# Twelve-stage transformer on one core: four stages rebuilt as software pipelines, and every stage's loads issued during the layer norm in front of it

## The chip, the cores and the metric

The kernel runs on one core of a Trainium2 chip. The metric is the device time of one execution in microseconds (us), the median of several runs. A core has five engines that run their own instruction streams and wait for each other on semaphores: PE (TensorE, matrix multiply), DVE (VectorE), ACT (ScalarE), POOL (GpSimd) and SP (SyncE, which issues the transfers here). SBUF is the working memory, PSUM the eight banks that PE writes into.

## The reference, cut to what matters

The state `x` has 32 batches of 100 tokens with 128 features. Twelve sublayers follow each other, each in the form `x = x + f(layernorm(x))`:

```
x = x + _L0_attn_ref(_layernorm(x), ...)    # stage 0   self attention, 16 heads of 64
x = x + _L0_xattn_ref(_layernorm(x), ...)   # stage 1   cross attention over 1444 context rows
x = x + _L0_ffn_ref(_layernorm(x), ...)     # stage 2   8 gated experts of 256, the best 2 weighted
x = x + _L1_attn_ref(_layernorm(x), ...)    # stage 3
x = x + _L1_xattn_ref(_layernorm(x), ...)   # stage 4   masked
x = x + _L1_ffn_ref(_layernorm(x), ...)     # stage 5   8 experts of 512 and a shared one
x = x + _L2_attn_ref(_layernorm(x), ...)    # stage 6   16 heads of 8, bias table
x = x + _L2_xattn_ref(_layernorm(x), ...)   # stage 7
x = x + _L2_ffn_ref(_layernorm(x), ...)     # stage 8   4 of 16 attention heads chosen per batch
x = x + _L3_attn_ref(_layernorm(x), ...)    # stage 9
x = x + _L3_xattn_ref(_layernorm(x), ...)   # stage 10  self attention, cross attention, feed-forward
x = x + _L3_ffn_ref(_layernorm(x), ...)     # stage 11  ternary weights, relu squared, a low-rank term
```

In a routed feed-forward the logits `xn @ router_w` go through a softmax; the two largest of the eight weights are kept (`comb`), and the output is the sum over experts of `comb[:, e] * ffn_e(x)`. Stage 11 computes `h = x @ tern(w_fc).T + gate * (x @ v.T @ fast_b.T @ u.T)` and then `relu(h)**2 @ tern(w_proj).T`, where `tern` rounds a weight to -1, 0 or 1 times a mean.

## The kernel before, in words

The state `xT` and its normalised copy `xn` stay in SBUF, features on the 128 partitions and the 3200 tokens (`TOK`) along the free dimension. Tokens are worked on in `NG` = 8 groups of `GT` = 400 (four batches). All of it is float32 but the scores of the cross attention. The trace shows each float32 matrix product as two matmul records, so its counts are twice the program's.

A `Stage` holds buffers and semaphores; when it ends, the semaphores are cleared and all engines meet at a barrier. Each of the twelve stages begins with a `layer_norm` Stage of its own and only then opens the Stage that does the work and whose SP block issues its loads. Names carry the stage: `s5ln` is the layer norm, `s5r` the router, `s5f` the experts.

- `top2_weights` (`s2r`, `s5r`): PE computes 32 small logit products, DVE works out the weights in a chain of dependent instructions with 64 small comparisons (L243, L244), PE turns the result (L206) and ACT stores it as `combT`. Nothing runs beside it.
- `experts_ffn` (`s2f`, `s5f`): it first loads all weights. For each group of tokens it goes through the units (an expert and a 128-wide slice of its hidden layer). PE computes the gate product (L317), for gated experts the up product (L320), ACT applies the function, DVE multiplies by `up` (L374) and by the expert's weight (L379), and PE adds the second product to the output (L331). To have the weight of a token on all partitions, PE multiplies `combT` by a selector (`pick`) into PSUM once per expert and group (L314). PE's order is `project(u)`, `reduce(u - 1)`.
- `narrow_self_attention` (`s6a`): a step is four of the 16 heads of a batch, 128 steps in all. PE computes scores (L1469), DVE scales, adds the table (L1578) and takes the maximum (L1581), ACT does four exponentials (L1529), DVE inverts the sums, POOL multiplies (L1519), PE transposes (L1475), ACT copies (L1534), PE multiplies by the values (L1484). `turn` of all four steps of a batch stands in PE's order in front of the scores of the next batch.
- `diagonal_attention` (`s10s`): for each of the eight groups the same chain from projection to output, one group after the other, through single buffers.
- `dense_ffn` (`s10f`, `s11f`): two-deep buffers, `reduce` one unit behind `project`; with the low-rank term of stage 11 two small products and two ACT copies stand at the head of each group, and each hidden unit has a third product with 16 rows (L2065).
- `ternary_weights` (`s11a`, `s11b`): a chain of nine DVE instructions, a transpose and a copy, in a Stage of its own for each of the two weights. `load_columns` (`s0c`, `s10c`, `s10w`, `s11w`) is a Stage that loads and waits.

## Time and profile before

| | |
|---|---|
| median of 3 runs | 7224.13 us (7221.8 to 7235.65) |
| the profiled execution, device time | 7235.25 us |
| its span, first to last instruction | 7233.3 us |
| mean granted TensorE clock | 0.923 |
| PE busy | 6303.2 us, 87% |
| DVE, ACT, POOL busy | 4347.9, 3847.3, 1414.8 us |

The span is what the rows below add up to; 1.95 us lie around it. The granted clock is a share of full speed: 1.0 is TensorE's level of 2.4 GHz, 0.5 that of 1.2 GHz. A matmul's end in the trace is modelled, so the distance from start to start is the better measure of its cost.

### The profile page before, as it was taken

Reading aid. Unit: us, or ns where it says so; the run is one execution under the profiler, and the core shown is the slowest. Engines: PE = TensorE matmul, PEld = TensorE weight load, DVE = VectorE, ACT = ScalarE, POOL = GpSimd, SP = SyncE. Lnnn points to the kernel's source line nnn. Section 1 sums busy time; section 2 is a strip of 40 time slices with the busy share of each in tenths; the row PEclk is TensorE's granted clock in tenths of the full one; section 3 lists DMA queues with packets and bytes.
Section 4 is the critical chain, followed back from the end, with each engine's and each line's share of the span. In section 5 each row is a group of like instructions: output and inputs, shape, how many; then the busy total and the mean of one; then the engine's idle time right before and its main releaser. Section 6 shows DMA issues by size and latency. Waiting matters only on the chain. (4 is left out here: it accounts for less than half of the span.)

```text
span 7233.3 us, 187535 instructions
## 1 busy us (share of the span) xinstructions
PE 6303.2 (87%) x75053; PEld 3922.4 (54%) x75053; DVE 4347.9 (60%) x10220; ACT 3847.3 (53%) x9411; POOL 1414.8 (20%) x986
## 2 busy tenths in 40 slices
PE   7978999997999979999998899667878986999878
PEld 4554555555445546666666344334555653666652
DVE  5757888885446557777775333443445754666631
ACT  4755777774126636666665333564435752666631
POOL 1212111110002234343441000221021211222200
PEclk9998999997999979999999899668989997999996
DMA  0006666662000046565652000002430002787700
GB/s 24 2 12 179 166 172 172 167 164 57 0 4 9 1 130 163 155 169 149 170 150 66 30 0 0 7 1 100 172 83 26 1 3 90 238 244 242 238 15 9
DMA packets 288115, 683.56 MB, mean 95 GB/s; under 512 B 114682, under 2 KB 145912, under 8 KB 286544
## 3 DMA queue, kind: packets, MB, share of 16 engines
q1 hardware_dynamic: 284240, 663.88, 31.6%
q8 instruction: 567, 9.29, 0.6%
q0 software_dynamic: 3072, 8.46, 0.5%
q14 instruction: 236, 1.93, 0.1%
HBM read 413.78 MB, written 242.88 MB: 91 GB/s over the span
## 5 line engine op out<-in xcount | busy, mean ns | idle before, releaser
L996 DVE CUSTOM_DVE_ANT_0 s4x_junk<-s4x_ps_ring,s4x_maskb 100x482 f32<-100x482 f32 (+1 forms) x1536 | 929.4, 656 | 277.4 <-PE s4x_ps_ring L718 244.3
L999 DVE TENSOR_REDUCE s1x_seg_max<-s1x_ps_ring 100x1 f32<-100x482 f32 (+1 forms) x1536 | 909.6, 653 | 176.7 <-PE s1x_ps_ring L718 174.8
L882 ACT ACTIVATE s4x_p<-s4x_ps_sc 128x800 f32<-128x800 f32 x768 | 601.4, 836 | 122.1 <-PE s4x_ps_sc L771 121.0
L882 ACT ACTIVATE s1x_p<-s1x_ps_sc 128x800 f32<-128x800 f32 x768 | 599.0, 836 | 66.1 <-PE s1x_ps_sc L771 65.6
L999 DVE TENSOR_REDUCE s10x_seg_max<-s10x_ps_ring 100x1 f32<-100x482 f32 (+1 forms) x768 | 460.9, 653 | 248.0 <-PE s10x_ps_ring L718 232.5
L718 PE MATMUL s1x_ps_ring<-s1x_kst,s1x_qmax 48*100 48x482 bf16 (+1 forms) x1536 | 414.9, 402 | 47.5 <-DVE s1x_seg_max L999 19.7
L379 DVE TENSOR_TENSOR s5f_hid<-s5f_acted,s5f_ps_wt 128x400 f32<-128x400 f32 x288 | 164.0, 571 | 328.9 <-ACT s5f_acted L356 227.3
L718 PE MATMUL s4x_ps_ring<-s4x_kst,s4x_qmax 48*100 48x482 bf16 (+1 forms) x1536 | 342.0, 394 | 18.9 <-DMA s4x_kst<-k_parts 15.1
L789 PE MATMUL s4x_ps_zps<-s4x_p,s4x_v 128*32 128x100 f32 x12288 | 345.4, 252 | 3.6 <-issue 3.6
L789 PE MATMUL s1x_ps_zps<-s1x_p,s1x_v 128*32 128x100 f32 x12288 | 347.3, 254 | 0.0
L356 ACT ACTIVATE s5f_acted<-s5f_ps_gate,s5f_b 128x400 f32<-128x400 f32 x288 | 170.8, 594 | 313.0 <-PE s5f_ps_gate L317 312.5
L882 ACT ACTIVATE s10x_p<-s10x_ps_sc 128x800 f32<-128x800 f32 x384 | 299.4, 835 | 49.0 <-PE s10x_ps_sc L771 48.6
L789 PEld LDWEIGHTS s1x_ps_zps<-s1x_p,s1x_v 128*32 128x32 f32 x12288 | 261.5, 110 | 73.3 <-issue 37.6
L789 PEld LDWEIGHTS s4x_ps_zps<-s4x_p,s4x_v 128*32 128x32 f32 x12288 | 259.4, 110 | 76.9 <-issue 68.9
L1519 POOL TENSOR_TENSOR s6a_pr<-s6a_pr,s6a_inv 100x400 f32<-100x400 f32 x128 | 108.9, 852 | 948.1 <-DVE s6a_inv L1585 948.1
L771 PEld LDWEIGHTS s4x_ps_sc<-s4x_qst,s4x_kst 51*128 51x128 bf16 x6144 | 231.5, 94 | 110.1 <-issue 1.1
L718 PE MATMUL s10x_ps_ring<-s10x_kst,s10x_qmax 96*100 96x482 bf16 (+1 forms) x768 | 232.9, 391 | 63.1 <-DMA s10x_kst<-k_parts 50.8
L771 PE MATMUL s4x_ps_sc<-s4x_qst,s4x_kst 51*128 51x100 bf16 x6144 | 277.5, 204 | 0.0
L936 POOL TENSOR_TENSOR s1x_krest<-s1x_k 128x1444 f32<-128x1444 f32 x32 | 93.8, 2931 | 934.4 <-ACT s1x_k L830 934.4
L763 PE MATMUL s4x_ps_sc<-s4x_maskbT,ident_bf 64*128 64x400 bf16 x1536 | 270.9, 334 | 0.0
L763 PE MATMUL s4x_ps_sc<-s4x_maskbS,s4x_swap 64*128 64x400 bf16 x1536 | 266.6, 329 | 0.0
L1260 POOL TENSOR_TENSOR s3a_pr<-s3a_pr,s3a_inv 100x400 f32<-100x400 f32 x128 | 109.1, 853 | 804.6 <-DVE s3a_inv L1342 804.2
(678 smaller groups left out, 14267.4 us busy)
## 6 DMA issues: line engine op xcount, KB each, us to landing
k_parts<-s1x_k SPq DMA_DIRECT2D x192, 384.0 KB, 6.6
s1x_kst<-k_parts SPq DMA_DIRECT2D x256, 288.0 KB, 4.8
k_parts<-s4x_k SPq DMA_DIRECT2D x192, 384.0 KB, 6.7
s4x_kst<-k_parts SPq DMA_DIRECT2D x256, 288.0 KB, 4.7
k_parts<-s10x_k SPq DMA_DIRECT2D x192, 384.0 KB, 5.1
s10x_kst<-k_parts SPq DMA_DIRECT2D x128, 576.0 KB, 6.1
s7xa_ctx<-in_ctx SPq DMA_DIRECT2D x32, 768.0 KB, 4.4
s1x_ctx<-in_ctxT SPq DMA_DIRECT2D x32, 722.0 KB, 7.1
```

The costliest lines, as they stand in the source:

```text
L356: i = nc.scalar.activation(acted[u % 2][:, :], gate_ps[u % 2][:, 0:GT], ACT.Gelu_apprx_tanh, bias=b1_sb[:, u:u + 1])
L379: nc.vector.tensor_tensor(hid[j][:, :], src[:, :], wt_ps[e % 2][:, 0:GT], ALU.mult).then_inc(hid_ready, 1)
L718: m = nc.tensor.matmul(bank[0:S, 0:w], qmax[bj][rows(x, RQ), pair, :], kst[bj][rows(x, RQ), pair, at:at + w], start=True, stop=True)
L763: nc.tensor.matmul(dst, pick[at, :], tile, start=(y == 0), stop=False, skip_group_check=True)
L771: m = nc.tensor.matmul(sc[g % 2][:, y, slot * S:(slot + 1) * S], kst[j][rows(x, RS), pair, c * KC:(c + 1) * KC], qst[j][rows(x, RS), pair, ...
L789: m = nc.tensor.matmul(zps[32 * n:32 * n + 32, quad * S:(quad + 1) * S], v1_all[j][:, at:at + 32], tile, start=(c == 0), stop=(c == NCH - 1))
L882: nc.scalar.activation(p[g % NP][:, :, :], sc[g % 2][:, :, 0:4 * S], ACT.Exp, scale=scale).then_inc(exp_done, 1)
L936: nc.gpsimd.tensor_tensor(krest[:, :], k[:, :], kpart[0][:, 0:S2], ALU.subtract).then_inc(k_used, 1)
L996: nc.vector.tensor_tensor_reduce(junk[((3 * pair + sg) * X + x) % 2][:, 0:w], bank[0:S, 0:w], maskb[bj][:, at:at + w], 1.0, -3.0e38, ALU.a ...
L999: nc.vector.tensor_reduce(top, bank[0:S, 0:w], AX.X, ALU.max).then_inc(ring_dve, 1)
L1260: nc.gpsimd.tensor_tensor(pr[:, heads(g), :], pr[:, heads(g), :], inv[:, heads(g)].unsqueeze(2).to_broadcast([S, 4, S]), ALU.mult).then_in ...
L1519: nc.gpsimd.tensor_tensor(pr[:, heads(g), :], pr[:, heads(g), :], inv[:, heads(g)].unsqueeze(2).to_broadcast([S, 4, S]), ALU.mult).then_in ...
```

## The change

1. `layer_norm` takes lists of loads and issues them on SP at its start. All stages but stage 7 open their own Stage first, allocate what is loaded, and pass the loads to the layer norm in front: weights, biases, tables, the first three contexts and the first mask of a cross attention. `load_columns` is gone.
2. Router and experts become one Stage, `routed_experts`. One expert (the shared one in stage 5; expert 0 in stage 2, weighted afterwards by POOL) is computed for all eight groups first (`N1` units), while DVE works out the weights; the 64 small comparisons are two large ones. The weights go to DRAM and come back as copies on all 128 partitions (`wt`), so the selector products are gone. `hid` has three buffers and `reduce` is two units behind `project`.
3. `narrow_self_attention` is one sequence of 128 steps with a shift for each engine; every second transposed block is copied by DVE.
4. `diagonal_attention` runs up to five groups at once, with double buffers; POOL does the multiplication, ACT the copy of q.
5. `dense_ffn` is unrolled, three-deep, for stage 10 alone. Stage 11 has `ternary_ffn`: both ternary weights in one Stage, the low-rank term folded into the first weight once (`bu`, `vbu`), and POOL does the squaring.

The core of the diff (the same loads are passed in the same way in the other stages):

```diff
@@ -103,6 +103,12 @@
+            for landed, pairs in loads:
+                for into, s in pairs:
+                    sp.dma_start(into, s).then_inc(landed, 16)
...
+    FIRST = n_exp - 1 if n_shared else 0
+    REST = [e for e in range(n_exp) if e != FIRST]
+    UNITS = [(a, FIRST, c) for a in range(NG) for c in range(HC)] + [(NG + a, e, c) for a in range(NG) for e in REST for c in range(HC)]
+    N1, N2 = NG * HC, len(REST) * HC
+    TURNS = {6 * HC - 1: 0, 7 * HC - 1: 1, **{N1 + a * N2 + 3: a + 2 for a in range(NG - 2)}}
+    cols = 2 * n_hidden if gated else n_hidden
+    parts = [slice(n * 128, n * 128 + 128) for n in range(cols // 128)]
...
+        norm([(loaded, loads), (loaded_first, first), (loaded_rest, rest)])
...
+            for a in range(NG):
+                sp.wait_ge(stored, a + 1)
+                sp.dma_start(G["comb_dram"][a, :, :], combT[0:E, columns(a)]).then_inc(written, 16)
+                sp.wait_ge(written, 16 * (a + 1))
+                if a >= 2:
+                    sp.wait_ge(hid_ready, N2 * (a - 1))
+                    if not n_shared:
+                        sp.wait_ge(weighted, a - 1)
+                for part, landed in ((slice(0, LOW), low_in), (slice(LOW, E), high_in)):
+                    sp.dma_start(wt[a % 2][:, part, :], G["comb_dram"][a, part, :].partition_broadcast(128)).then_inc(landed[a % 2], 16)
...
+            def project(v):
+                a, e, c = UNITS[v]
+                j = v % 2
+                x = xn[:, columns(a)]
+                if v == 0:
+                    pe.wait_ge(loaded_first, 16 * len(first))
+                if v == N1:
+                    pe.wait_ge(loaded_rest, 16 * len(rest))
+                after(pe, act_done, v - 1)
...
+                m = nc.tensor.matmul(logit_ps[:, b * E:(b + 1) * E], xn[:, b * S:(b + 1) * S], w_sb[:, :], start=True, stop=True)
+            m.then_inc(logits_ready, 1)
+            for v in range(len(UNITS)):
+                project(v)
+                if v >= 2:
+                    reduce(v - 2)
+                if v in TURNS:
+                    turn(TURNS[v])
+            reduce(len(UNITS) - 2)
+            reduce(len(UNITS) - 1)
...
+            for v in range(len(UNITS)):
+                unit(v)
+                if v in EVACUATIONS:
+                    evacuate(EVACUATIONS[v])
+                if v == EXP_AT:
+                    act.wait_ge(shifted, 1)
+                    nc.scalar.activation(prob[:, :, :], logit[:, :, :], ACT.Exp).then_inc(exp_done, 1)
+                if v in TURNS:
+                    store(TURNS[v])
...
+                for v in range(N1):
+                    j = v % 2
+                    pool.wait_ge(up_copied, v + 1)
+                    after(pool, hid_used, v - 2)
+                    nc.gpsimd.tensor_tensor(hid[v % 3][:, :], acted[j][:, :], up[j][:, :], ALU.mult).then_inc(hid_first, 1)
+            for a in range(NG):
+                pool.wait_ge(evacuated, a + 1)
+                part = y[:, columns(a)]
+                if not n_shared:
+                    wait_weights(pool, a, FIRST)
+                    nc.gpsimd.tensor_tensor(part, part, wt[a % 2][:, FIRST, :], ALU.mult).then_inc(weighted, 1)
+                    pool.wait_ge(weighted, a + 1)
+                nc.gpsimd.tensor_tensor(xT[:, columns(a)], xT[:, columns(a)], part, ALU.add).then_inc(pool_added, 1)
...
+            other = prob[:, :, :].unsqueeze(2).to_broadcast([S, B, E, E])
+            own = prob[:, :, :].unsqueeze(3).to_broadcast([S, B, E, E])
+            nc.vector.tensor_tensor(pair[:, :, :, :], other, own, ALU.is_gt)
...
+                if c == 0:
+                    wait_weights(dve, a, e)
+                dve.wait_ge(hid_used, v - 2)
+                nc.vector.tensor_tensor(hid[v % 3][:, :], src[:, :], wt[a % 2][:, e, :], ALU.mult).then_inc(hid_ready, 1)
+                if a > NG and n % N2 == 2:
+                    add_out(a - NG - 1)
+            add_out(NG - 1)
 
 
 def stage_ffn0(nc, G, I):
...
+        early = [(weights_in, loads)] + [(ctx_in[b], [(ctx[b][:, :], I["ctxT"][b])]) for b in range(3)]
+        if masked:
+            mask8 = st.sb("mask8", [S, S2], U8)
+            mask8T = st.sb("mask8T", [KC, NCH, S], U8)
+            mask8S = st.sb("mask8S", [KC, NCH, S], U8)
+            swap = st.sb("swap", [128, 128], BF16)
+            loads += [(swap[64 * x:64 * x + 64, :], G["ident_bf"][64 - 64 * x:128 - 64 * x, :]) for x in range(2)]
+            early += [(mask_in, [(mask8[:, :], I["mask"][0])]),
+                      (maskT_in, [(mask8T[:, :, :], I["maskT"][0])] +
+                       [(mask8S[64 * x:64 * x + 64, :, :], I["maskT"][0, 64 - 64 * x:128 - 64 * x]) for x in range(2)])]
+        norm(early)
...
+            for s in range(-5, STEPS + 3):
+                if s % 2 and s + 5 < STEPS:
+                    scores(s + 5)
+                    scores(s + 6)
+                if 0 < s <= STEPS:
+                    turn(s - 1)
+                if s % 4 == 0 and s // 4 in BEHIND:
+                    fill(BEHIND[s // 4])
+                if s % 4 == 2 and s >= 6:
+                    values((s - 6) // 4)
+            fill(NUMBER["o", NG - 1])
...
+            for s in range(STEPS + 4):
+                if s < STEPS:
+                    softmax(s)
+                if s % 2 and 2 <= s < STEPS + 2:
+                    copy_turned(s - 2)
+                if s % 4 == 3 and s >= 7:
+                    copy_z((s - 7) // 4)
...
+            for s in range(-3, STEPS + 2):
+                if s + 3 < STEPS:
+                    lowest(s + 3)
+                if s % 2 == 0 and s >= 2:
+                    copy_turned(s - 2)
+                if 0 <= s < STEPS:
+                    invert(s)
+                if s % 4 == 2 and s // 4 in BEHIND:
+                    read(BEHIND[s // 4])
...
+            for i in range(NG + 4):
+                if i < NG:
+                    project(i)
+                if 1 <= i < NG + 1:
+                    scores(i - 1)
+                if 2 <= i < NG + 2:
+                    turn(i - 2)
+                if 3 <= i < NG + 3:
+                    values(i - 3)
+                if i >= 4:
+                    project_out(i - 4)
...
+            for i in range(NG + 4):
+                if i < NG:
+                    copy_k(i)
+                    copy_v(i)
+                if 1 <= i < NG + 1:
+                    lowest(i - 1)
+                    invert(i - 1)
+                if i >= 4:
+                    add_out(i - 4)
...
+
+            pe.wait_ge(weights_in, 16 * 6)
+            nc.tensor.matmul(lr_ps[:, :], fast_b, uT, start=True, stop=True).then_inc(lr_full, 1)
+            pe.wait_ge(lr_read, 1)
+            nc.tensor.matmul(lr_ps[:, :], v, bu[:, :], start=True, stop=True).then_inc(lr_full, 1)
+            turn(0)
+            pe.wait_ge(fcT_ready, 1)
+            project(0)
+            project(1)
+            turn(1)
+            pe.wait_ge(projT_ready, 1)
+            reduce(0)
+            for u in range(2, len(UNITS)):
+                project(u)
+                reduce(u - 1)
+            reduce(len(UNITS) - 1)
...
+        @block.gpsimd
+        def _(pool):
+            for u in range(len(UNITS)):
+                pool.wait_ge(h_read, u + 1)
+                after(pool, hid_used, u - 2)
+                nc.gpsimd.tensor_tensor(hid[u % 3][:, :], rel[u % 2][:, :], rel[u % 2][:, :], ALU.mult).then_inc(hid_ready, 1)
...
+            dve.wait_ge(weights_in, 16 * 6)
+            ternary(0, fc, 4)
+            dve.wait_ge(turned, 1)
+            dve.wait_ge(lr_read, 2)
+            nc.vector.tensor_tensor(fcT[:, :, :], turn_ps[0][:, :].rearrange("p (c n) -> p c n", c=HC), vbu[:, :, :], ALU.add).then_inc(fcT_ready, 1)
+            ternary(1, proj, 1)
```

## Rows read from the trace of the kernel before

**Rows 1.** stretches: us, busy of PE, PEld, DVE, ACT, POOL (x), PEclk, DMA

```profile
1756.40:2141.80 385.40, 334.73 (x992) 178.74 (x992) 172.31 (x343) 71.23 (x139) 0.00 (x0) 0.93 0.03 10
3957.80:4507.70 549.90, 495.92 (x1408) 250.72 (x1408) 191.75 (x378) 177.76 (x299) 0.00 (x0) 0.94 0.03 10
4532.00:4941.60 409.60, 266.47 (x1952) 154.25 (x1952) 186.13 (x420) 257.53 (x1185) 108.87 (x128) 0.61 0.01 4
5936.90:6053.50 116.60, 71.75 (x272) 49.51 (x272) 35.94 (x64) 21.76 (x81) 4.16 (x8) 0.69 0.01 3
6933.20:6990.40 57.20, 49.31 (x128) 23.86 (x128) 5.08 (x9) 19.70 (x33) 0.00 (x0) 0.94 0.03 10
7043.30:7226.60 183.30, 150.33 (x232) 53.08 (x232) 33.66 (x61) 24.70 (x48) 0.00 (x0) 0.63 0.01 4
7043.30:7064.80 21.50, 2.23 (x8) 1.43 (x8) 10.67 (x21) 0.00 (x0) 0.00 (x0) 0.55 0.10 30
4626.00:4640.00 14.00, 9.50 (x71) 6.45 (x74) 6.03 (x14) 8.19 (x38) 3.41 (x4) 0.50 0.00 1
```

**Rows 2.** waits of PE: line, releaser, total us, times, longest

```profile
PE s6a_ps_b L1475 <- POOL s6a_pr L1519: 136.2, 116, 4.2
...
PE s5r_ps_turn L206 <- DVE s5r_mx L262: 21.5, 1, 21.5
...
PE s4x_ps_sc L700 <- DMA s4x_swap<-ident_bf: 7.5, 1, 7.5
...
PE s1x_ps_sc L700 <- DMA s1x_wo<-in_L_xattn_Wo: 4.6, 1, 4.6
```

**Rows 3.** timeline, stage 9 to stage 10: start us, us, what

```profile
5908.84 0.57 DVE L1351 TENSOR_TENSOR xT<-xT,s9a_ps_o 128x400 f32<-128x400 f32 x1 [5.80 <-PE s9a_ps_o L1221]
5910.18 0.35 SPq L1631 DMA_DIRECT2D s_cols<-in_L_cols  x1
...
5912.63 0.50 PEld L111 LDWEIGHTS s10ln_ps_mean<-xT,mean_mat 128*128 128x128 f32 x2 [4.47 <-issue]
```

**Rows 4.** timeline of PE, stage 5

```profile
4208.23 0.83 PE L314 MATMUL s5f_ps_wt<-s_comb,s5f_pick 128*128 x2
4208.91 0.83 PE L317 MATMUL s5f_ps_gate<-xn,s5f_w 128*128 x2
```

**Rows 5.** groups of PE, stage 5: busy us, mean ns

```profile
L198 PE MATMUL s5r_ps_logit<-s5r_router,xn 128*100 128x8 f32 x64 | 10.8, 314 | 4.4 <-DMA s5r_router_b<-in_L_ffn_router_b 4.4
```

**Rows 6.** groups of DVE, router of stage 5

```profile
L244 DVE TENSOR_TENSOR s5r_tie<-s5r_prob 100x64 f32<-100x64 f32 x32 | 6.9, 217 | 0.0
...
L246 DVE TENSOR_TENSOR s5r_tie<-s5r_tie,s5r_earlier 100x2048 f32<-100x2048 f32 x1 | 2.3, 2292 | 0.0
```

**Rows 7.** the page, groups of instructions

```profile
L379 DVE TENSOR_TENSOR s5f_hid<-s5f_acted,s5f_ps_wt 128x400 f32<-128x400 f32 x288 | 164.0, 571 | 328.9 <-ACT s5f_acted L356 227.3
```

**Rows 8.** groups of POOL, stage 7

```profile
L2556 POOL TENSOR_TENSOR s7xb_ca<-xn,s7x_a_all 128x400 f32<-128x400 f32 x8 | 8.3, 1038 | 45.1 <-PE s7xb_ps_o L2541 26.0 <-SPq L45 19.0
```

**Rows 9.** timeline of PE, stage 6, clock 0.50

```profile
4628.47 1.67 PE L1469 MATMUL s6a_ps_b<-s6a_kT,s6a_qT 32*100 32x400 f32 x8
4630.07 1.56 PE L1484 MATMUL s6a_ps_z<-s6a_prT,s6a_v 100*32 100x100 f32 x32
...
4638.84 0.91 PE L1475 MATMUL s6a_ps_b<-ident,s6a_pr 100*100 100x100 f32 x4 [0.54 <-POOL s6a_pr L1519]
4639.68 0.99 PE L1469 MATMUL s6a_ps_b<-s6a_kT,s6a_qT 32*100 32x400 f32 x3
```

**Rows 10.** groups of ACT, stage 10, first attention

```profile
L2200 ACT ACTIVATE s10s_pr<-s10s_t,s10s_low 100x100 f32<-100x100 f32 x32 | 11.7, 366 | 62.0 <-DVE s10s_low L2224 62.0
```

**Rows 11.** timeline of PE, stage 11

```profile
7108.70 1.70 PE L2063 MATMUL s11f_ps_h<-xn,s_fcT 128*128 x2
7110.34 1.70 PE L2065 MATMUL s11f_ps_h<-s11f_t,s_uT 16*128 16x400 f32 x2
```

**Rows 12.** the page, DMA issues: KB each, us to landing

```profile
s10x_kst<-k_parts SPq DMA_DIRECT2D x128, 576.0 KB, 6.1
```

1057 lines of the change are left out of this document (500 added, 557 removed).

## The prediction

> **What bounds the kernel now.** I read the page first (PE busy 87% of the span, other engines 20 to 60%), then the names in order of time, which show twelve stages strictly one after the other. So every stage has a limit of its own, and I cut the trace into stretches at the last instruction of a layer norm and of the stage behind it [rows 1]. The first six stretches are what is rebuilt: 385.4 + 549.9 + 409.6 + 116.6 + 57.2 + 183.3 = 1702.0 us of 7233.3. Three have a high clock and a busy PE (0.93 or 0.94); three are at 0.61, 0.69 and 0.63 with no engine busy throughout. The waits of PE, summed by line, come next: in stage 6 PE waits 136.2 us for POOL's products, one step after the other [rows 2]. The same view shows one wait per stage for its first loads, 7.5 us down to 4.6 us in the six unrebuilt Stages that have one (0, 1, 3, 4, 9 and the cross attention of 10), 38.6 us together [rows 2]. The timeline and the groups by line give the cost of single instructions.
>
> **Loads.** Between stages without a load the next engine starts about 0.8 us after the last DVE instruction (it ends at 5909.41, SP issues at 5910.18) [rows 3]; with the 0.6 us of that instruction PE waits some 1.5 us at any stage change. The loads then cost 38.6 - 6 x 1.5 = 29.6 us. Two column loads, `s0c` and `s10c`, are whole Stages: 5910.18 to 5912.63, 2.45 us each [rows 3], 4.9 us. Together 34.5; the two layer norms with a gain end with an ACT copy that stays, so I take 33. A layer norm lasts over 20 us and has no transfer of its own, which covers the loads; if they were late or the ramp behind them were set by something else, these 33 us would be lost, no more. The issues go past nothing on SP, since SP is idle in a layer norm. The rest of the loads lies in the stretches.
>
> **Stages 2 and 5.** Start to start, two products of 400 columns at full clock are 0.67 us apart (4208.23, 4208.91) [rows 4]; I use 0.672. Before, stage 5 has 8 x (36 + 36 + 9 + 1) = 656 of them, 441 us; the rest is the router, the load of the weights and `reduce` waiting for DVE. After, the selectors are gone: 8 x 73 = 584, 392.4 us. Stage 2: 8 x 48 = 384, 258.0 us. With `reduce` two units behind, a hidden unit has over 2 us from its projection to its use, and needs one ACT and one DVE instruction of 0.57 to 0.6 us [rows 7]; so PE bounds. In front stand the 32 logit products, 10.8 us [rows 5]. The router's DVE chain, for which PE waited 21.5 us [rows 2], loses 64 comparisons of 0.217 us for two like the 2048-element multiplication at 2.29 [rows 6], 9 us; it runs beside the first expert, which holds PE for 32 x 1.34 = 43 us in stage 5 and 16 x 2.02 = 32 in stage 2. ACT's exponential now queues behind the second unit, which makes the chain about 7 us later but not later than the first `turn` (behind 30 us and 22 us of PE work). Turns 3.7 us, slow clock at the start 4, entry 0.9, the two ACT function switches 1, the last addition 1.5, hand-over to the weights 1: stage 5 10.8 + 392.4 + 12 = 415, **gain 135**; stage 2 with the same terms 281, **gain 104**. The weights' path is new: a write, a wait on SP, and two copies of 4 x 400 x 4 bytes x 128 = 819 KB per group. The nearest transfer from DRAM, 576 KB, lands in 6.1 us [rows 12], so a copy in 8.7 us at that rate; a group lasts 28 us or more and buffers are double, so it is hidden; behind SP's waits for them stand only the copies of later groups. Without that cover each stage would stall for the excess.
>
> **Stage 6.** Per step DVE needs (186.1 + 64 copies x 0.57 + 484 gaps x 0.04) / 128 = 1.89 us, ACT (257.5 - 64 x 0.5) / 128 = 1.76 [rows 1, 7]. PE at half clock (the last stretch, clock 0.50) [rows 1] needs: a turn 0.84 (4638.84 to 4639.68); scores 1.60 (4628.47 to 4630.07), now for two instead of four steps, so 0.80; values 1.56 / 4 = 0.39 [rows 9]; the fills of a group, 6 products of 1.63 [rows 11] and v at about 1.9, / 16 = 0.73: 2.76 us per step, about half of it at full clock. So the bound is DVE at full clock and PE at half clock. The new order does not add full-array products, and the clock was at full 22% of the time (0.61) [rows 1]; I take that share: 1 / (0.78 / 2.76 + 0.22 / 1.89) = 2.51 us. With 17 us of entry and end, 128 x 2.51 + 17 = 338, **gain 72**. Bounds: 1.89 gives 259, 2.76 gives 370. The Trainium skill (TensorE: Matmul & The Clock Gate, Part 4) says that a transpose does not count as PE-busy for the clock gate. By it the denser transposes would not raise the clock, and the stage would lie at 370 rather than 259; this trace does not separate transposes from the rest.
>
> **Stage 10, first attention.** DVE has 35.9 us [rows 1] for 8 groups, 4.5 each; q's copy and the multiplication (1.2) leave it. `lowest` and `invert` of a group stand together, so the four exponentials (1.5 us) [rows 10] lie in DVE's path: 3.3 + 1.5 + gaps 0.6 = 5.4 us per group, against PE's 4.6 at full clock and 10.7 at half. PE is 85% busy with full products, which I take for full clock. 7 + 8 x 5.4 + 14 for the last groups = 64, **gain 52**; at half clock 99.
>
> **Stage 10, feed-forward.** 64 x 0.672 = 43.0, entry, slow start and end 6.5: 49.5, **gain 8**. The load was 5 us of it.
>
> **Stage 11.** The prologue took 21.5 us [rows 1]; 5.2 of it is the load beyond a stage change, two stage changes fall, so 14.5. The loop loses the 16-row product and the low-rank pair. At half clock products are 1.63 us apart (7108.70, 7110.34) [rows 11], 0.67 at full. POOL squares now, 1.04 us [rows 8], behind 0.5 of ACT; with two hand-overs 1.85 us from projection to use, while `reduce` is one unit behind: the period T is (1.85 + 1.34) / 2 = 1.6 us, where T solves "projection, 1.85, two products, two periods later". 32 x 1.6 + 14.5 + 4 (slow start) + 1.2 = 71, **gain 112**. PE is then 84% busy, full products alone; at half clock the period is 3.26 and the gain 59. The Trainium skill (GPSIMD Engine Reference, Key points) says that POOL shares its SBUF interfaces with DVE, which slows both where DVE has two SBUF inputs; the new multiplication by `wt` is of that kind. By it the router chain of stage 2, beside POOL's sixteen products, could grow by 16 us and PE stall by 9; the sum would be 9 us higher.
>
> **The sum.** 33 + 104 + 135 + 72 + 52 + 8 + 112 = 516 us. The profiled execution lasted 7235.25 us, 11.1 over the median; 7235.25 - 516 = 6719, or, from the median of 7224.13, **6708 us**.
>
> **Rivals.**
> - The clock rises in stage 6, since PE has no more waits of 4 us: DVE bounds, 259, total 6629. Against it: what fills the gaps is transposes and short products.
> - The clock stays low in the rebuilt attention stages and in stage 11: +32 +35 +53 = 6828. For it: stage 11 stayed at 0.63 in spite of long runs without a wait [rows 1, 11]. Against it: there a third of the products had 16 rows, and stage 5 runs at 0.94. The rule of the Trainium skill on transposes, named above, speaks for it in the two attention stages.
> - The loads hide nothing, or the first expert waits for the router: +33, up to +20 more, 6741 to 6761.
> - The weights' copies are late and DVE waits in each group. At 8.7 us per copy they take 17.4 of 28 us; beyond 28 us for both the excess counts eight times in stage 2: at 40 us, +96, 6804.
> - Slower than before: the same copies, from one DRAM row to 128 partitions. The 516 us are gone when sixteen groups take 8 x 28 + 8 x 43 + 516 = 1084 us, 68 us each, 24 GB/s. The row's rate is 94 GB/s [rows 12].
>
> **Chances.** The forecast 0.50, the high clock 0.14, the low clock 0.14, loads or router 0.13, late copies 0.07, slower than before 0.01; within 0.2% (14 us), which is about what a measurement of this kernel can tell from no change, 0.01. Faster is all but 0.02. The range: 6620 holds the high clock, 6820 all but the full low-clock case and the latest copies; that leaves out 2 in 10. The likeliest case alone spans 6670 to 6750.
>
> **What would show it.** In the profile after: PE waits on loads at stage starts fall to about 1.5 us; products in the experts 0.67 us apart with no idle behind DVE, 415 and 281 us from the layer norm's end; the copies landing within 10 us; stage 6 at 2.5 us per step with DVE under 80% busy and a clock near 0.6; stage 10's attention at 64 us and stage 11 at 71 us with clocks above 0.85. The prediction is wrong if a clock goes the other way, if PE waits for `wt`, or if POOL's or DVE's instructions become longer beside each other.

## The result, and the profile after

The changed kernel takes 6631.39 us in the median of four runs (6620.92 to 6638.14), the kernel before 7225.54 us beside it (7221.8 to 7235.65): a ratio of 0.9174, with a 95% interval of 0.9158 to 0.9190. The forecast was 6708 us in a range of 6620 to 6820. The direction and the range held; the gain is 594 us where 516 were forecast. The profiled execution has a span of 6629.1 us against 7233.3, PE is busy 91% of it (before 87%), and the mean granted clock is 0.954 (before 0.923).

The rebuilt stages, cut as in [rows 1] from the last instruction of a layer norm to the last of the stage. The columns are those of [rows 1]: the stretch, its length, the busy time of PE, PEld, DVE, ACT and POOL with counts, the clock, the share of the DMA engines, GB/s. In order: stage 2, stage 5, stage 6, stage 10's first attention, its feed-forward, stage 11.

```profile
1745.70:2026.40 280.70, 274.88 (x864) 158.59 (x864) 150.28 (x245) 82.06 (x164) 42.11 (x32) 0.98 0.13 48
3827.20:4241.80 414.60, 412.54 (x1264) 233.73 (x1264) 167.96 (x282) 183.17 (x308) 9.81 (x8) 0.98 0.09 32
4264.70:4547.90 283.20, 250.29 (x1952) 143.81 (x1952) 206.02 (x484) 228.12 (x1121) 109.06 (x128) 0.73 0.01 1
5533.70:5580.80 47.10, 40.41 (x272) 31.40 (x272) 24.88 (x49) 24.32 (x89) 6.82 (x8) 1.00 0.00 1
6453.20:6499.70 46.50, 44.92 (x128) 25.02 (x128) 4.92 (x8) 19.28 (x33) 0.00 (x0) 0.96 0.00 0
6554.40:6621.80 67.40, 57.79 (x140) 25.26 (x140) 14.49 (x28) 17.76 (x35) 27.23 (x32) 0.87 0.00 0
```

Against the forecast, in us (the last row is the span's 604.2 less the others):

| term | before | forecast | after | gain forecast | gain measured |
|---|---|---|---|---|---|
| stage 2 | 385.4 | 281 | 280.7 | 104 | 104.7 |
| stage 5 | 549.9 | 415 | 414.6 | 135 | 135.3 |
| stage 6 | 409.6 | 338 | 283.2 | 72 | 126.4 |
| stage 10, first attention | 116.6 | 64 | 47.1 | 52 | 69.5 |
| stage 10, feed-forward | 57.2 | 49.5 | 46.5 | 8 | 10.7 |
| stage 11 | 183.3 | 71 | 67.4 | 112 | 115.9 |
| loads, and all other stages | | | | 33 | 41.7 |

Four terms are within 4 us. Two carry the error: stage 6 (54 us) and stage 10's first attention (17 us). The last row is 9 us off. Half of that is stage 4, which gained 10.3 us where its load was forecast at 6.0. The cross attention of stage 10 took 821.4 us here and 828.3 before, 6.9 less where its load was forecast at 5.9; but it took between 821.4 and 839.3 us in the thirteen profiles from here on, though only one of the kernels changes anything in it. So neither its gain nor the 9 us of the last row can be told from the spread of such stages.

In stage 5 PE's timeline (start, length, operation; "x2" is one product) shows the two products of a unit 0.67 us apart with nothing between them, where before [rows 4] a selector product stood among them.

```profile
4000.11 0.83 PE L297 MATMUL s5f_ps_out<-s5f_hid,s5f_w 128*128 128x400 f32 x2
4000.78 0.83 PE L272 MATMUL s5f_ps_gate<-xn,s5f_w 128*128 128x400 f32 x2
4001.45 0.83 PE L297 MATMUL s5f_ps_out<-s5f_hid,s5f_w 128*128 128x400 f32 x2
```

PE's waits over the span (line, releaser, total us, times, longest) have a single row left of the 136.2 us for POOL in stage 6 [rows 2], and no wait for a router or for the copied weights:

```profile
PE s6a_ps_t L1512 <- POOL s6a_pr L1547: 26.6, 32, 2.1
...
PE s2f_ps_out L297 <- POOL s2f_hid L363: 3.4, 4, 1.1
...
PE s11f_ps_o L2318 <- POOL s11f_hid L2354: 3.3, 6, 2.1
```

The copies of the weights, on the DMA page of stage 5's stretch, are as far from the limit as forecast or farther: 800 KB in 5.1 us (5.7 in stage 2) where 8.7 was worked out from [rows 12].

```profile
s5f_wt<-comb_parts SPq DMA_DIRECT2D x16, 800.0 KB, 5.1
```

### The profile page after: what moved, and what is told of

Its sections match the earlier page's. It is cut to its first block and busy times, and to the rows that moved or that the text cites. A ratio compares the mean times of both kernels' runs of the same rounds, so it can differ in the third digit from the quotient of the medians.

```text
span 6629.1 us, 184907 instructions
## 1 busy us (share of the span) xinstructions
PE 6003.4 (91%) x74689; PEld 3825.1 (58%) x74689; DVE 4283.8 (65%) x10040; ACT 3830.2 (58%) x9376; POOL 1496.8 (23%) x1058
## 3 DMA queue, kind: packets, MB, share of 16 engines
q14 instruction: 247, 2.02, 0.1%
## 5 line engine op out<-in xcount | busy, mean ns | idle before, releaser
L430 DVE TENSOR_TENSOR s5f_hid<-s5f_acted,s5f_wt 128x400 f32<-128x400 f32 x256 | 147.5, 576 | 230.2 <-ACT s5f_acted L342 227.1
L342 ACT ACTIVATE s5f_acted<-s5f_ps_gate,s5f_b 128x400 f32<-128x400 f32 x256 | 151.9, 594 | 196.6 <-PE s5f_ps_gate L272 196.6
L272 PE MATMUL s5f_ps_gate<-xn,s5f_w 128*128 128x400 f32 x576 | 243.6, 505 | 0.7 <-ACT s5f_hid L337 0.7
L297 PE MATMUL s5f_ps_out<-s5f_hid,s5f_w 128*128 128x400 f32 x576 | 242.5, 503 | 0.0
```

The costliest lines, as they stand in the source:

```text
L272: m = nc.tensor.matmul(gate_ps[j][:, 0:GT], w1_sb[:, e, parts[c]], x, start=True, stop=True)
L297: nc.tensor.matmul(out_ps[a % 2][:, 0:GT], w2_sb[:, e, c, :], hid[v % 3][:, :], start=start, stop=stop).then_inc(hid_used, 1)
L342: nc.scalar.activation(acted[j][:, :], gate_ps[j][:, 0:GT], ACT.Gelu_apprx_tanh, bias=b1_sb[:, u:u + 1]).then_inc(act_done, 1)
L430: nc.vector.tensor_tensor(hid[v % 3][:, :], src[:, :], wt[a % 2][:, e, :], ALU.mult).then_inc(hid_ready, 1)
```

## Experiments

Each kernel is the changed one with the edit shown. Stages meet at barriers, so a stage's own stretch shows an edit more sharply than the whole time does. How far a stretch moves without an edit is seen in the profiles of the kernels that leave it alone. Stage 2 took 277.4 to 280.7 us there, stage 5 411.4 to 414.6, and stage 11 67.4 each time. Stage 6 took 276.2 to 284.1 us in six profiles (the changed kernel's and those of experiments 6 to 10), with a mean of 281 and clocks of 0.73 to 0.77. Experiments 5, 6, 7, 9 and 10 were executed once each, so of them only the stages are read, from one profile.

**1. Loads issued behind the layer norm.**

```diff
         def _(sp):
+            sp.wait_ge(normed, NG)
             for landed, pairs in loads:
```

> The changed kernel with one difference: SP issues every early load when the layer norm in front has finished (it waits for its last DVE result) instead of when it starts. My forecast had 33 us for the loads of the six stages that are not rebuilt, of which 29.6 us are waits of PE and 4.9 us two column loads, which keep no stage of their own here; in the rebuilt ones the first load then costs 4 to 5 us each in six places (stages 2, 5, 6, 10 twice, 11). Theory A (a load costs what PE waited for it before, 5 to 8 us less the 1.5 us of a stage change): 30 + 26 = 56 us slower than the changed kernel, 6687 us. Rival B (the contexts that come early shorten the ramp of the cross attentions too, which would explain why the unrebuilt stretches gained 42 us and not 33): 62 to 72 us slower, with stages 1 and 4 alone 8 to 12 us longer each. Rival C (the loads are in the shadow of something else): under 40 us.

Measured: ratio 0.9252 (0.9236 to 0.9267), 0.0078 more than the changed kernel's, times 7237 us of the kernel before: 56 us slower, with an uncertainty of some 16 us from the two intervals. PE's waits (rows as above) show where:

```profile
PE s4x_ps_sc L739 <- PEq L48: 10.6, 1, 10.6
...
PE s0a_ps_unit L1214 <- DMA s0a_bqk<-in_L_attn_b_K: 5.6, 1, 5.6
...
PE s3a_ps_unit L1214 <- DMA s3a_wk<-in_L_attn_Wk: 5.3, 1, 5.3
PE s9a_ps_unit L1214 <- DMA s9a_wk<-in_L_attn_wk: 5.2, 1, 5.2
PE s11f_ps_lr L2322 <- DMA s_gate<-in_L_ffn_gate: 4.8, 1, 4.8
```

The whole time is at theory A's sum and rules out C, but its uncertainty reaches into B's 62 to 72. By stages it is uneven: stage 4 grew by 10.8 us, as rival B had it, stage 1 did not grow (1190.9 against 1194.3 us), stages 2, 5, 6 and 11 grew by 3.5, 4.5, 4.2 and 3.3, and stage 10's first attention by 5.8. The cross attention of stage 10 grew by 14 us, more than its load accounts for; the excess is within its spread of 18 us. The 3 to 6 us of the other stages are the loads' price, about what PE waits for them; over 20 of the 56 us lie in the rebuilt stages, where my sum had them inside the stages' terms.

**2 and 3. More work for PE in stage 6: products, or transposes.** `extra` stands at the start of each `fill`.

```diff
+            def extra(kind, group):
+                for k in range(4 if kind == "o" else 1):
+                    nc.tensor.matmul(fill_ps[:, 0:GT], wq_sb[:, :], src[:, group * GT:(group + 1) * GT], start=True, stop=True)
```

```diff
+            def extra(kind, group):
+                for k in range(20 if kind == "o" else 5):
+                    nc.tensor.transpose(fill_ps[:, k % 4 * 128:(k % 4 + 1) * 128], src[:, group * GT:group * GT + 128], G["ident"][:, :])
```

> The changed kernel with more work for PE in stage 6: before each of the projections that fill the pipeline (q, k, v, and the four products of o) PE computes as many products of 128x128 weights and 400 columns again into the same bank, 7 per 16 steps; nobody reads them. That is 7 x 0.67 / 16 = 0.29 us more of PE per step at full clock, 0.58 at half clock. Stage 6 takes 283.2 us now, 2.06 us per step in the loop, and the granted clock falls to 0.5 for 10 to 14 us in every 34, always in the part between v's projection and o's. Theory A (the clock follows the products that fill the array; in the loop ACT, at 1.81 us per step, is the bound at full clock): the clock stays up, mean over 0.85, and the stage is no longer than now, 265 to 285 us, in spite of a fifth more work for PE. Rival B (the clock does not depend on them): mean 0.73 as now, PE needs 3.1 us per step in the slow part, 1 / (0.6 / 2.0 + 0.4 / 3.1) = 2.33, the stage takes 315 to 325 us.

> As the kernel with the repeated products, but what PE does besides is transposes: five of 128x128 for each of those 7 products, 35 per 16 steps into the same bank, about as much time of PE (0.085 to 0.11 us each at full clock, 0.17 to 0.21 at half: 0.19 to 0.24 and 0.37 to 0.46 us per step). Theory A (transposes do not count for the clock): the mean clock of the stage is at or under 0.73, PE needs about 2.9 us per step in the slow part, and the stage takes 300 to 325 us. Rival B (they count like products): the clock rises as with the products, mean over 0.82, and the stage takes 265 to 290 us.

Measured, stage 6 with the products and then, in a second fence, with the transposes (columns as in [rows 1]):

```profile
4257.30:4555.50 298.20, 263.53 (x2064) 151.27 (x2064) 205.35 (x484) 228.42 (x1121) 109.31 (x128) 0.83 0.01 1
```

```profile
4256.70:4542.80 286.10, 249.57 (x2232) 160.76 (x2232) 205.92 (x484) 227.55 (x1121) 109.08 (x128) 0.85 0.01 1
```

The clock rose with either, from 0.73 to 0.83 and 0.85. With the products the stage became 15 us longer; with the transposes it took 286.1 us, 2 more than the longest of the six profiles without an edit to it. So neither theory of the first pair holds as written: the clock did follow PE's added work, and the stage did not become shorter. What the clock alone is worth this does not tell, for the added work takes PE's time too and makes the block in front of the next transposes longer (DVE's longest wait for them is 6.8 and 6.1 us, against 4.0). Of transposes, rival B is right. The Trainium skill (TensorE: Matmul & The Clock Gate, Part 4) says that a transpose does not count as PE-busy for the clock gate; this pair of runs speaks against it, since 280 added transposes of 128x128 brought the clock as high as 56 added products did.

**4. The output projection of stage 6 in four steps.** Experiment 2 made a block longer, the products that stand together in PE's order in front of the next transposes. The changed kernel's timeline of DVE at the point where PE has the four products of `o` in front of its next transposes (in brackets the idle time ahead and who ended it):

```profile
4403.92 0.57 DVE L1608 TENSOR_REDUCE s6a_low<-s6a_t 100x4 f32<-100x400 f32 x1
4408.41 0.57 DVE L1613 COPY s6a_prT<-s6a_ps_t 100x400 f32<-100x400 f32 x1 [3.92 <-PE s6a_ps_t L1512]
```

and PE's:

```profile
4402.04 5.00 PE L1489 MATMUL s6a_ps_fill<-s6a_zT,s6a_wo 128*128 128x400 f32 x8
4406.97 0.92 PE L1505 MATMUL s6a_ps_b<-s6a_kT,s6a_qT 32*100 32x400 f32 x4
4407.82 0.90 PE L1512 MATMUL s6a_ps_t<-ident,s6a_pr 100*100 100x100 f32 x8
```

```diff
+    PARTS = {4 * b - 1 + k: (n, k) for b, n in BEHIND.items() if FILLS[n][0] == "o" for k in range(4)}
...
             for s in range(-5, STEPS + 3):
...
+                if s in PARTS:
+                    fill_part(*PARTS[s])
+                if s % 4 == 0 and s // 4 in BEHIND and s not in PARTS:
                     fill(BEHIND[s // 4])
```

`fill_part` makes one of the four products, and DVE reads their sum one step later.

> The changed kernel with one difference in stage 6: the four products of the output projection, which stand in one block in PE's order (2.7 us at full clock, 5.0 at half) in front of the next transposes, stand in four steps, one in each, and DVE reads the sum one step later. Nothing is added or taken away. In the changed kernel DVE waits 3.9 us and ACT 2.9 us once in every group of 16 steps for the transposes behind that block, and a group takes 33.0 us, where ACT needs 16 x 1.81 = 29.0. Theory A (what the loop loses over ACT's work is that block): a group falls to 29.5 to 31 us, stage 6 from 283 to 262 to 270. Rival B (PE's half clock is the loss): the block's work stays, so the stage is within 4 us of 283, or longer, if the clock falls further when the full products no longer stand together.

Measured: stage 6 in 271.7 us, 11.5 less than in the changed kernel's profile, a little short of theory A's window and outside rival B's:

```profile
4264.90:4536.60 271.70, 237.26 (x1952) 132.46 (x1952) 209.05 (x484) 228.17 (x1121) 109.11 (x128) 0.77 0.01 1
```

A second kernel with this edit (experiment 11) had 274.7 us. Both lie below all six profiles without it (276.2 to 284.1); against their mean of 281 the edit is worth 6 to 9 us, so some of the 11.5 is spread. The mechanism is plainer than the sum: DVE waits 36.5 and 37.8 us for the transposes in the two, against 48.9 to 55.8 in the six.

The groups of 16 steps (the four batches of a group of 400 tokens), from one first DVE instruction to the next, took 28.0, 33.6, 29.7, 33.1, 35.5, 31.4 and 29.8 us, where in the changed kernel all but the first took 32.6 to 33.6. The two groups of 29.7 and 29.8 us, 1.86 us per step, had full clock for 0.76 of their time, not for all of it as the expectation of experiment 12 has it; ACT's instructions alone make 228.2 / 128 = 1.78. The whole time, 0.9178 (0.9162 to 0.9193), can't be told from the changed kernel's.

**5. All turned blocks copied by DVE.** ACT's `copy_turned` is taken out and DVE calls its own at every step:

```diff
-                if s % 2 == 0 and s >= 2:
+                if s >= 2:
                     copy_turned(s - 2)
```

> The changed kernel with one difference in stage 6: DVE copies all the transposed blocks, not every second one. By the instructions ACT then needs 1.81 - 0.25 = 1.56 us per step and DVE 1.61 + 0.285 = 1.90; PE's work is the same. My forecast had the loop against DVE's work at full clock (1.89) and PE's at half (2.76). Theory A (ACT's 1.81 and PE's blocks decide; DVE's new 1.90 is just above the old bound): 2.02 us per step become 2.0 to 2.1, stage 6 within 10 us of 283. Rival B (DVE decided): each step grows by 0.28, the stage to 319. Rival C (ACT decided alone): each step falls by up to 0.12, to 268.

Measured: stage 6 in 303.7 us, 20.5 more, between A and B:

```profile
4255.30:4559.00 303.70, 271.43 (x1952) 154.65 (x1952) 235.30 (x548) 202.41 (x1057) 109.35 (x128) 0.67 0.01 1
```

DVE's load does count (rival C falls), and the stage lost more than DVE's own bound asks: at 1.90 us per step plus the 26 us of entry and end it would be 269. The clock fell to 0.67; four groups took 35.6 to 38.1 us, and those of 38 had full clock for only 7 of each 38 us. PE's work was the same and only DVE's copies were added, so the clock fell with the pace of the loop. That the lower clock then slowed the loop further, beyond what DVE asks, is my reading; no run holds the clock fixed.

**6. Experts one behind.**

```diff
-                if v >= 2:
-                    reduce(v - 2)
+                if v >= 1:
+                    reduce(v - 1)
```

> The changed kernel with the second product of a hidden unit one unit behind the first in stages 2 and 5, as before the change; the rest of the rebuilding stays. From projection to use a unit needs ACT and one DVE instruction in stage 5 (0.59 + 0.57 and hand-overs, about 1.4 us), ACT and two DVE instructions in stage 2 (about 2.1 us). Theory A (the second unit of distance is needed to keep PE without waits): stage 5's period becomes (1.4 + 1.34) / 2 = 1.37 to 1.42 instead of 1.344, 8 to 20 us more over 288 units; stage 2's (2.2 + 2.02) / 2 = 2.05 to 2.15 instead of 2.016, 5 to 15 us more over 128. Rival B (the gain is the absent selector products alone, 72 x 0.67 = 48 and 64 x 0.67 = 43 us): within 3 us of 414.6 and 280.6.

Measured: stage 5 in 441.3 us (26.7 more), stage 2 in 291.9 (11.3 more): theory A, with stage 5 above its range. The stretches, stage 5 first:

```profile
3827.50:4268.80 441.30, 438.75 (x1264) 214.68 (x1264) 167.74 (x282) 183.32 (x308) 9.55 (x8) 0.98 0.08 30
1738.40:2030.30 291.90, 283.03 (x864) 151.27 (x864) 149.91 (x245) 82.13 (x164) 39.74 (x32) 0.96 0.13 46
```

PE seems busy throughout, and the sum of waits shows 1.1 us for the units of stage 5. The timeline tells it. The wait for `hid` stands at the load of the weights (PEld), so the second product's weights are no longer loaded beside the first product, and a unit takes 1.44 to 1.46 us in place of 1.344.

```profile
4002.38 0.30 PEld L297 LDWEIGHTS s5f_ps_out<-s5f_hid,s5f_w 128*128 128x128 f32 x2 [0.59 <-DVE s5f_hid L429]
4002.39 0.94 PE L297 MATMUL s5f_ps_out<-s5f_hid,s5f_w 128*128 128x400 f32 x2
```

Two things are lost there, 0.1 us each. DVE's `hid` ends at 4002.33, where the product could have begun at 4002.28; and the two records of the product stand 0.43 us apart in place of 0.336, since its second load comes late as well. Every other product shows both, so two units lose 0.22 us.

**7. The router alone.** PE waits for the weights before its first unit, and ACT's exponential stands ahead of its first unit:

```diff
+            pe.wait_ge(comb_ready, 1)
             for v in range(len(UNITS)):
                 project(v)
```

> The changed kernel with PE waiting, in stages 2 and 5, for the experts' weights before the first unit, and ACT computing the router's exponential before its first unit: the chain of DVE is no longer beside the first expert. The chain takes 23.8 us in stage 2 (of which it waits 6.6 us for ACT, which is behind two units) and 21.5 in stage 5 (4.6 of them so). Theory A (the first expert covers the chain whole): stage 2 grows by 16 to 20 us and stage 5 by 17 to 21. Rival B (half of the cover is lost again in the slower chain or in the first turns): under 10 us each.

Measured: 9.3 us more in stage 2, which is rival B's "under 10", and 15.6 in stage 5, between A and B. PE's new waits are 15.1 us and, here, 18.2:

```profile
PE s5f_ps_gate L272 <- DVE s5f_comb L407: 18.2, 1, 18.2
```

So 5.8 and 2.6 us of the cover are given back when the chain runs beside the experts. Part of it is seen in stage 2, where PE's 3.4 us for POOL (the row above) are gone, the exponential no longer stands between units, and POOL no longer works beside DVE.

**8. Stage 11 two behind.** `reduce(u - 2)` behind `project(u)`, both of the last at the end.

```diff
             for u in range(2, len(UNITS)):
                 project(u)
-                reduce(u - 1)
+                reduce(u - 2)
+            reduce(len(UNITS) - 2)
             reduce(len(UNITS) - 1)
```

> The changed kernel with one difference in stage 11: the second product of a hidden unit stands two units behind the first, not one. A unit now takes 1.577 us (27 units from 6576.43 to 6619.02), PE's two products 2 x 0.672 = 1.344. Theory A (the wait for POOL's squaring sets the period, as T = (1.85 + 1.34) / 2 had it): the unit falls to 1.35 us, 32 x 0.23 = 7 us less, stage 11 from 67.4 to 60 us, the whole 6624. Rival B (the products themselves are slowed by something else, such as the clock at the start or the weights' load): within 2 us of now.

Measured: stage 11 in 59.7 us, 7.7 less; products are 0.67 us apart:

```profile
6590.00 0.83 PE L2318 MATMUL s11f_ps_o<-s11f_hid,s11f_projT 128*128 128x400 f32 x2
6590.67 0.83 PE L2311 MATMUL s11f_ps_h<-xn,s11f_fcT 128*128 128x400 f32 x2
6591.34 0.83 PE L2318 MATMUL s11f_ps_o<-s11f_hid,s11f_projT 128*128 128x400 f32 x2
```

Theory A to 0.3 us. The whole, 0.9154 (0.9131 to 0.9177), can't be told from the changed kernel's 0.9174 (0.9158 to 0.9190), as is to be expected of 8 us.

**9 and 10. A third product in stage 11, of 16 rows or of 128.** The product's result is overwritten by the real one behind it. For the second kernel its operands are `projT[:, c, :]` (`fcT[:, c, :]` for the first two units) and all 128 rows of `src`:

```diff
                 after(pe, h_read, u - 2)
+                nc.tensor.matmul(h_ps[u % 3][:, 0:GT], bu[:, 0:128], src[0:16, columns(g)], start=True, stop=True)
                 nc.tensor.matmul(h_ps[u % 3][:, 0:GT], fcT[:, c, :], src[:, columns(g)], start=True, stop=True).then_inc(h_full, 1)
```

> The changed kernel with one addition in stage 11: in front of each hidden unit's first product PE computes a product with 16 rows of weights and 400 columns into the same bank, whose result the real product overwrites, as the low-rank term's product of the kernel before had 16 rows. Nothing else. At full clock the three products of a unit take about 3 x 0.75 = 2.3 us (a matmul record of 400 columns takes 0.336 us after one of its own form and 0.42 to 0.44 at a change between 128 and 16 rows), at half clock 4.6 to 4.9 (0.67, and 0.80 to 0.83). Theory A (the products with 16 rows kept the clock of this stage low before, 0.63 over the stage and 0.5 in the long stretches, for they use an eighth of the array): the clock falls from 0.87 to under 0.7 and the stage takes 110 to 170 us. Rival B (the clock was low before because PE waited or began low, not for the 16 rows): the clock stays over 0.85 and the stage takes 85 to 95 us.

> The companion: the added product has 128 rows of weights and 400 columns, in the same place and as often, overwritten likewise. Both theories: three products of 0.672 us, 2.02 us per unit, PE without waits, clock over 0.85, the stage 13 + 3 + 32 x 2.02 = 80 us. Against the kernel with 16 rows it tells what the rows do from what a third product does.

Measured, with 16 rows and then with 128:

```profile
6536.80:6636.70 99.90, 93.04 (x204) 36.40 (x204) 14.36 (x28) 17.79 (x35) 27.22 (x32) 0.85 0.00 0
```

```profile
6542.20:6623.00 80.80, 73.89 (x204) 39.92 (x204) 14.42 (x28) 17.80 (x35) 27.23 (x32) 0.92 0.00 0
```

Theory A falls: with a third of the products at 16 rows the clock rose to full once the loop ran, and stayed there to its end, 68 us. The stage was longer than rival B had it because products of unlike form stand farther apart, here at full clock:

```profile
6600.22 0.83 PE L2319 MATMUL s11f_ps_o<-s11f_hid,s11f_projT 128*128 128x400 f32 x2
6600.98 0.93 PE L2311 MATMUL s11f_ps_h<-xn,s11f_bu 16*128 16x400 f32 x2
6601.85 0.94 PE L2312 MATMUL s11f_ps_h<-xn,s11f_fcT 128*128 128x400 f32 x2
6602.62 0.83 PE L2319 MATMUL s11f_ps_o<-s11f_hid,s11f_projT 128*128 128x400 f32 x2
```

That is 2.40 us for three products against 3 x 0.67. The companion with 128 rows took 80.8 us, as expected.

**11 and 12. A version with the good edits together, and the same with PE kept busy.** Experiments 4 and 8; stage 7's loads passed to the layer norm in front; and in stage 10's first attention:

```diff
                 if 1 <= i < NG + 1:
                     lowest(i - 1)
-                    invert(i - 1)
                 if i >= 4:
                     add_out(i - 4)
+                if 1 <= i < NG + 1:
+                    invert(i - 1)
```

> The changed kernel with four edits: the second product two units behind in stage 11 and the output projection of stage 6 in four steps, both as measured alone (7.7 and 11.5 us); in stage 10's first attention DVE adds a group's result between the maximum and the reciprocal, where it waits 1.6 us for the four exponentials; and stage 7, the one stage whose loads the change left alone, opens its Stages first and gives its weights and first two contexts to the layer norm in front. Theory: each edit keeps what its stage shows. Stage 10's period is DVE's own path (4.85 us per group, PE's is 4.6), so it falls to 4.6 and the stage from 47.1 to 45 us; rival: PE is the bound there and nothing changes. Stage 7's PE waits 7.3 us for its first context, of which 1.5 are the stage change: 5.8 us less; rival: the ramp behind it takes it back. Together 27 us less than the changed kernel: a ratio to the kernel before of 0.9137 (0.9174 for the changed kernel); without stages 7 and 10, 0.9147.

> The kernel of the four edits, and in stage 6 PE makes, before the projections q, k, v and o of a group, 5, 8, 12 and 10 transposes of 128x128 into the same bank that nobody reads (35 per 16 steps, 0.2 us per step at full clock). In the kernel with the divided output projection, groups that ran at full clock took 29.7 us (1.86 per step, against ACT's 1.81) and those with a slow part 33 to 35.5; transposes raised the share of full clock from 0.46 to 0.70 when they were added alone. Theory A (the rest of the loss is the clock): nearly all groups take 29.7 to 30.5, stage 6 falls from 271.7 to 258 to 264, the whole by another 8 to 14 us. Rival B (the added work on PE costs what the clock gives): 268 to 280.

Measured: 6618.7 us against 7231.98 before, 0.9153 (0.9141 to 0.9166), and with the added transposes 6606.6 us, 0.9134 (0.9121 to 0.9146). By stages of the first: stage 11 59.4 us and stage 6 274.7, nearly as measured alone; stage 7 with its layer norm 286.4 us against 297.3, 10.9 less where 5.8 was expected (its stretch was granted 1.00 of the clock, against 0.97); stage 10's first attention 0.5 us longer, no gain. They come to 27 us less, but the profiled span is only 12 us shorter (6617.0): the cross attention of stage 10 took 18 us back (839.3 us in this profile, the longest of all; 827.9 in the other). The interval of the first overlaps the changed kernel's, that of the second lies below it: the second is faster than both kernels of this case. The two kernels differ in the transposes alone, and the five executions with them (6598 to 6610 us) lie just below the five without (6610 to 6629), so the transposes help by some 12 us in the medians. Where, the profiles don't show. Stage 6 has 271.4 us with them,

```profile
4267.30:4538.70 271.40, 239.64 (x2197) 151.47 (x2197) 208.47 (x484) 228.03 (x1121) 109.36 (x128) 0.86 0.01 2
```

3.3 less than without and within rival B's 268 to 280, not theory A's 258 to 264; a difference of 3 us is also within the stage's spread. Most groups took 30.5 to 31.2 us, so the transposes seem to have taken back the greater part of what the clock gave (0.86 against 0.76). The cross attention alone differs by 11 us between the two profiles, more than their spans do (9.5), so one profile of each can't place the gain.

## Why the prediction was right, and where it was off

**Loads: right, as far as the spread lets one say.** 33 us were forecast for the unrebuilt stages and 42 measured. In experiment 1 the whole was 56 us (within some 16), as worked out from the same terms, and in the changed kernel no stage start waits for a load but stage 7's and stage 8's; the weights of stage 8 depend on heads that are chosen in the stage itself. Stage 4 gained 10.3 us, not 6; in kernels that leave it alone it took 1329.7 to 1336.6 us, so that much may be chance.

**Stages 2 and 5: right within 1 us, by their own steps.** 384 and 584 products at 0.672 us make the two stages; the router and the load are covered. Experiment 7 prices the router's cover at 9.3 and 15.6 us net, experiment 6 the second unit of distance at 11.3 and 26.7 us. The absent selectors (72 x 0.67 = 48 us in stage 5) and that distance are separate gains; the forecast had both in one step, that PE bounds with a unit over 2 us from its use.

The rule that I weighed, the Trainium skill's GPSIMD Engine Reference, Key points (POOL shares its SBUF interfaces with DVE), shows here in kind, and not in the size that I worked out. The same instruction of the router takes 3.00 us beside an addition by POOL in the changed kernel and 2.29 where POOL is idle (experiment 7). First the changed kernel, then the other:

```profile
3851.89 3.00 DVE L400 TENSOR_TENSOR s5f_pair<-s5f_pair,s5f_tie 100x2048 f32<-100x2048 f32 x1
```

```profile
3856.96 2.29 DVE L400 TENSOR_TENSOR s5f_pair<-s5f_pair,s5f_tie 100x2048 f32<-100x2048 f32 x1
```

In stage 2 four instructions of the chain were longer by 0.83, 0.71, 0.74 and 0.51 us, 2.8 us in all, where I had put up to 16. POOL waited more than DVE did: six of its multiplications took 13.5 us, and one alone takes 1.03 (POOL's timeline). Single records show when: the three that ran beside DVE's instructions with two sources (L395, L396, L400) took 3.07 to 3.10 us each, and one beside DVE's sum with one source (L401) took 1.04. That fits the rule's condition, two SBUF inputs.

```profile
1766.70 13.47 POOL L363 TENSOR_TENSOR s2f_hid<-s2f_acted,s2f_up 128x400 f32<-128x400 f32 x6 [2.91 <-ACT s2f_up L334]
1781.41 1.03 POOL L363 TENSOR_TENSOR s2f_hid<-s2f_acted,s2f_up 128x400 f32<-128x400 f32 x1 [1.25 <-ACT s2f_up L334]
```

The stage took 280.7 us, not the 290 that follow from that sentence.

**Stage 6: the step that failed.** The forecast had DVE as the bound at full clock, PE with 2.76 us per step at half clock, and full clock for 22% of the time, 2.51 us in all; measured were 2.02 us per step (first to last, 257.0 us over 127 steps), and 0.46 of the loop at full clock. Three things were off.
- The price of PE at half clock. I took 1.63 us for a product of 400 columns from stage 11 before [rows 11]; there each product of 128 rows stands beside one of 16 rows. In stage 6 the four products of `o`, eight records, have their weight loads 0.67 us apart at half clock (4402.76, 4403.43 and so on), 1.33 per product; a turn is 0.68 us (4400.68 to 4402.04 for two), not 0.84. PE's step at half clock is then 0.68 + 0.80 + 0.37 + (6 x 1.33 + 1.84) / 16 = 2.46 us, and with the forecast share 1 / (0.78 / 2.46 + 0.22 / 1.89) = 2.31, a stage of 312 us: 26 of the 55 us.
- The share. The shorter loop brings each group's full-array products sooner, and most of PE's idle gaps are gone (26.6 us of waits for POOL in place of 136.2). With 0.46 in the same formula it is 2.16 us and 293 us: 19 more. I had noted that the new order adds no such products and kept the old share; the share is not a property of the work alone, it moves with how densely it is done. Experiments 2 and 3 show it rising with added work, and experiment 5 falling with a slower loop and the same work of PE.
- The form of the sum. A clock that is low for 10 to 14 us of every 34 need not cost its full price, since ACT and DVE can work ahead from buffers; this I argue and have not shown. What they can't pass is a block: experiment 4 got 6 to 9 us from the order alone.

The last 10 us I have not split further, and the stage's own spread is 8. Nor did I name the right engine at full clock: it is ACT as much as DVE (81% and 73% busy), at 1.78 us per step against the 1.86 of the shortest groups of experiment 4. What the clock is worth there, apart from the block, stays partly open: no run held stage 6 at one level. In the six profiles without an edit, groups in the middle of the loop with full clock for 0.62 or 0.63 of their time took 32.6 to 33.1 us and those with 0.72 to 0.81 took 30.8 to 31.2. So the two go together; which of them leads, these do not say.

The rival "clock rises in stage 6", 6629 us in all, gives the measured 6631, but by another sum: it had stage 6 at 259 us, and the rest comes from stage 10 and the loads. That the time lay in the range, 11 us above its lower end, is owed to the room left for this rival and so in part to luck: nearly all terms erred to the same side.

**Stage 10's first attention: the bound was misnamed, and its size was off.** DVE's path was forecast at 5.4 us per group as what bounds the loop, against 4.6 of PE; the full loop runs at 4.85 us. The timeline, from one `t` to the next (ACT's four exponentials lie between the second and the third row):

```profile
5552.67 0.57 DVE L2228 SCALAR_TENSOR_TENSOR s10s_t<-s10s_ps_s,s10s_mask 100x400 f32<-100x400 f32 x1
5553.28 0.57 DVE L2231 TENSOR_REDUCE s10s_low<-s10s_t 100x4 f32<-100x400 f32 x1
...
5555.47 0.18 DVE L2236 RECIPROCAL s10s_inv<-s10s_tot 100x4 f32<-100x4 f32 x1 [1.62 <-ACT s10s_pr L2187]
5555.56 0.60 DVE L2241 SCALAR_TENSOR_TENSOR xn<-s10s_ps_o,s10s_cols,xn 128x400 f32<-128x400 f32 x1
```

DVE's instructions follow each other with hardly a gap, the 0.6 us that I added. But PE's do so too, at 4.85 us from one group's transposes to the next (its timeline, in the middle of which values, output, projections and scores follow each other in the same way):

```profile
5552.47 0.51 PE L2139 MATMUL s10s_ps_t<-ident,s10s_pr 100*100 100x100 f32 x4
5552.81 1.06 PE L2147 MATMUL s10s_ps_z<-s10s_prT,s10s_v 100*128 100x100 f32 x8
...
5556.62 0.87 PE L2132 MATMUL s10s_ps_s<-s10s_kT,s10s_qT 128*100 128x100 f32 x8
5557.32 0.51 PE L2139 MATMUL s10s_ps_t<-ident,s10s_pr 100*100 100x100 f32 x4
```

Experiment 11 separates them: with the addition moved into DVE's wait for the exponentials, DVE waits for PE instead (0.76, 0.30 and 0.24 us for the output, `k` and `v`), and the interval stays 4.86 us. So PE's own work, 4.85 us and not 4.6, is the bound, and DVE's path was just as long beside it.

In the last groups projections no longer stand between, so the mean over the seven intervals is 4.34 us, and entry and end together are 47.1 - 7 x 4.34 = 16.7 us, where I had 8 x 5.4 and 21. The 17 us divide into 13 for the groups (43.2 against 30.4) and 4 for the ends. The clock was 1.00 here, as forecast.

**Stage 11: right in mechanism, with some luck in the number.** A unit takes 1.577 us against the 1.6 of T = (1.85 + 1.34) / 2, and removing the wait (experiment 8) gives 0.24 us per unit back. But POOL's squaring takes 0.85 us, not the 1.04 of [rows 8]; with that the formula gives 1.50, so the way from projection to use is longer in some other part, which I have not traced. Of the 3.6 us by which the term was off, the units make 0.7; the rest lies in the prologue, the slow start and the end, 16.9 us where I had 19.7. The clock rose as forecast, but the reason that I gave in the rivals, a third of the products with 16 rows, is refuted by experiment 9. Left are the waits at each group's head in the kernel before; they were not tried.

**Late copies, slower than before:** neither; 5.1 us for 800 KB, with no wait of DVE for `wt`.

## What to carry to other kernels

Price a product from a row in which its neighbours have the form that they will have in the new order: a product behind a change between 16 and 128 rows took 0.19 us more at full clock and 0.30 more at half, spread over its two records. Where engines run ahead of each other through buffers, look for long blocks in an in-order queue; four products in a row cost 6 to 9 us of 281 in stage 6 without an instruction more. And where a wait can be moved off by one more unit of distance, count the weight load with it: in experiment 6 it did not go ahead of the wait, and a second product one unit behind took 1.45 us per unit where two units behind took 1.34. Before an edit's few microseconds are read from a stage, read the same stage in profiles that leave it alone: stage 6 moved by 8 us by itself, stage 10's cross attention by 18.
